# Router logits out of the down projection, one step earlier, with ScalarE's row scaling moved

## The edit

The router's weights, with their mean taken off each column, are applied to the unnormalised rows: since the layer norm takes off the mean and scales, the logits are rstd times (h1 times the centred weights), plus the bias. h1 is the sum of a table row and the down projection, so the table gets 8 more columns (`table_po` rows of 392) and the down weights 8 more (`DE` = 136), both worked out in the setup. `h1_sb` then holds 136 columns, and the logits are the last 8 times `ln_rstd`. The transposes of the normalised rows, their copy and the router's product are gone. The fourth sequence's 136 columns don't fit the bank and go into `OX[1]`, so the residual sum is two instructions and the down projection has to wait for the v copies and gate sums of the step after.

All routing work on a step moves one step ahead (`ppp` becomes `pp` in ranks, top, choice, places and top values' exponential), so that two steps, not three, are routed among the experts' tiles. `schedule` parts stand between head sums 0 and 1 and start one step sooner. `scale_xn` stands at the end of ScalarE's step.

```diff
-    PO = D + INNER
+    DE = D + NE
+    PO = DE + INNER
...
-            wd = mix("wd", [P, KT, D])
+            wd = mix("wd", [P, KT, DE])
...
-        WEIGHTS_IN = 16 * (7 + 2 * KT + 2 * G + 2)
+        WEIGHTS_IN = 16 * (6 + 2 * KT + 2 * G + 1)
...
-        PEELED = 24
+        PEELED = 16
...
+            sp.dma_start(wr[:, :], w_r).then_inc(router_in, 16)
+            sp.dma_start(wd[:, :, 0:D], w_down.rearrange("(k p) n -> p k n", p=P)).then_inc(router_in, 16)
...
+            sp.wait_ge(trouter_kept, 1)
             sp.dma_start(table_po.rearrange("(t p) n -> p t n", p=VR), tpo_sb[:, :, :]).then_inc(table_po_out, 16)
...
+                    pe_.wait_ge(router_in, 32)
+                    pe_.wait_ge(ones_ready, 1)
+                    T.matmul(bank[5][:, 0:NE], ones_pp[:, :], wr[:, :], start=True, stop=True).then_inc(router_summed, 1)
                     pe_.wait_ge(wup_in, 16)
+                    pe_.wait_ge(router_centred, 1)
...
+                T.matmul(bank[4][0:VR, (t - 1) * NE:t * NE], emb_nT[:, (t - 1) % 2, :], wr_centred[:, :], start=True, stop=True)
                 T.matmul(bank[2 + (t - 1) % 2][0:VR, :], emb_nT[:, (t - 1) % 2, :], wup[:, :], start=True, stop=True).then_inc(up_done, 1)
+            for k in range(KT):
+                last = T.transpose(bank[6][:, k * P:(k + 1) * P], wd[:, k, 0:D], ident[:, :])
+            last.then_inc(down_T, 1)
+            pe_.wait_ge(down_T_kept, 1)
+            for k in range(KT):
+                last = T.matmul(bank[5][:, k * NE:(k + 1) * NE], wd_T[:, k, :], wr_centred[:, :], start=True, stop=True)
+            last.then_inc(down_router, 1)
...
                 if not tail:
                     wait(pe_, k_tm_kept, 2, st.next, 1)
+                    if st.n < NSTEP - 2:
+                        wait(pe_, gates_biased, G, st.next.next, G)
+                        wait(pe_, v_kept, G, st.next.next, G)
...
                 for b in range(G):
+                    to = PJ[0][:, b * DE:(b + 1) * DE] if b < G - 1 else OX[1][:, 0:DE]
                     for k in range(KT):
-                        last = T.matmul(PJ[0][:, b * D:(b + 1) * D], y[:, k, b * L:(b + 1) * L], wd[:, k, :], start=k == 0, stop=k == KT - 1)
+                        last = T.matmul(to, y[:, k, b * L:(b + 1) * L], wd[:, k, :], start=k == 0, stop=k == KT - 1)
...
                 wait(pe_, state_kept, G, st.before, b + 1)
+                if b == 0:
+                    wait(pe_, h1_summed, 1, st.prev, 1)
...
                 if b == 0:
                     wait(pe_, k_tm_kept, 2, st, 2)
-                    wait(pe_, h1_summed, 1, st.prev, 1)
...
-                if pp.exists:
-                    turn_xn(pp, None if is_last(st) else nx)
-                attend(st, 3, lambda: route(pp) if pp.exists else None)
+                attend(st, 3)
...
-                if i == 4:
-                    wait(pe_, place_steps, 4, last3[0], 1)
-                    turn_xn(last3[1], to=PJ[1])
                 if i == 6:
-                    route(last3[1])
...
+                    wait(pe_, place_steps, 4, LAST.prev, 1)
+                    rank(LAST)
+                    totals(LAST)
...
+            V.tensor_tensor(tpo_sb[:, :, D:DE], bank[4][0:VR, 0:VT * NE].rearrange("p (t e) -> p t e", e=NE),
+                            spread[:, :].unsqueeze(2).broadcast_to([VR, VT, NE]), ALU.mult).then_inc(trouter_kept, 1)
+            dve.wait_ge(down_T, 1)
+            V.tensor_copy(wd_T[:, :, :], bank[6][:, 0:KT * P].rearrange("p (k n) -> p k n", k=KT)).then_inc(down_T_kept, 1)
+            dve.wait_ge(down_router, 1)
+            V.tensor_copy(wd[:, :, D:DE], bank[5][:, 0:KT * NE].rearrange("p (k e) -> p k e", k=KT)).then_inc(down_router_kept, 1)
...
-                V.tensor_tensor(h1_sb[st.g][:, :, :], PJ[0][:, :].rearrange("p (b d) -> p b d", b=G), po_rows[st.g][:, :, 0:D], ALU.add).then_inc(h1_summed, 1)
+                V.tensor_tensor(h1_sb[st.g][:, 0:G - 1, :], PJ[0][:, 0:(G - 1) * DE].rearrange("p (b d) -> p b d", b=G - 1), po_rows[st.g][:, 0:G - 1, 0:DE], ALU.add)
+                V.tensor_tensor(h1_sb[st.g][:, G - 1, :], OX[1][:, 0:DE], po_rows[st.g][:, G - 1, 0:DE], ALU.add).then_inc(h1_summed, 1)
...
             def keep_logits(st):
-                wait(dve, logits_out, 1, st, 1)
-                V.tensor_tensor(logits[:, :, :], PJ[1][:, 0:G * NE].rearrange("p (b e) -> p b e", b=G), brb[:, :].unsqueeze(1).broadcast_to([P, G, NE]), ALU.add).then_inc(top_steps, 1)
+                wait(dve, ln_scaled, 1, st, 1)
+                V.tensor_tensor(logits[:, :, :], h1_sb[st.g][:, :, D:DE], ln_rstd[:, :].unsqueeze(2).broadcast_to([P, G, NE]), ALU.mult).then_inc(logits_scaled, 1)
+                wait(dve, logits_scaled, 1, st, 1)
+                V.tensor_tensor(logits[:, :, :], logits[:, :, :], brb[:, :].unsqueeze(1).broadcast_to([P, G, NE]), ALU.add).then_inc(top_steps, 1)
...
-                    part = st.n - 2 * CUTS[b + 1] - 3
+                    part = st.n - 2 * CUTS[b + 1] - 2
...
-                if ppp.exists:
-                    find_top(ppp)
+                if pp.exists:
+                    keep_logits(pp)
+                    find_top(pp)
                 if not is_last(st):
                     bias_gates(nx, (2, 3))
...
                 sum_heads(st, 0)
...
+                if pp.exists:
+                    place_tokens(pp)
+                    probabilities(pp)
+                parts(st)
                 sum_heads(st, 1)
...
-                def between():
-                    if pp.exists:
-                        keep_logits(pp)
-                    parts(st)
-                sum_heads(st, 3, between)
+                sum_heads(st, 3)
...
-                if pp.exists:
-                    scale_xn(pp)
-                if not is_last(st):
-                    log_gates(nx)
-                if ppp.exists:
-                    exp_top(ppp)
-                exp_weights(st, range(LATE, NH))
-                if not is_last(st):
-                    exp_rows(nx)
-                if pp.exists:
-                    keep_xn(pp)
...
+                if not is_last(st):
+                    log_gates(nx)
+                if pp.exists:
+                    exp_top(pp)
+                exp_weights(st, range(LATE, NH))
+                if not is_last(st):
+                    exp_rows(nx)
+                if pp.exists:
+                    scale_xn(pp)
...
-                if i == 11:
+                if i == 6:
                     scale_xn(LAST)
...
-                if i == 18:
+                if i == 10:
                     A.preload_act_table_set("natural_log_exp_and_others")
-                    exp_top(LAST.prev)
                     exp_top(LAST)
```

More of the change, by code:

```diff
@@ L168, in build @@
         ident = sb("ident", [P, P])
-        h1_sb = [sb(f"h1_sb{g}", [P, G, D]) for g in range(2)]
+        h1_sb = [sb(f"h1_sb{g}", [P, G, DE]) for g in range(2)]
         ln_stats = sb("ln_stats", [P, G, 6])
@@ L640, in project_qk @@
                         wait(pe_, cols_kept, 1, st, 1)
-                        if st.prev.exists and st.prev.prev.exists:
-                            wait(pe_, xn_T_kept, 1, st.prev.prev.prev, 1)
                     for k in range(KT):
@@ L717, in turn_gates @@
                 wait(pe_, k_tm_kept, 2, st.prev, 2)
-                ranked = st.prev.prev.prev if st.prev.exists and st.prev.prev.exists else st.prev
-                if ranked.exists:
-                    wait(pe_, place_steps, 4, ranked.prev, 1)
+                if st.prev.exists and st.prev.prev.exists:
+                    wait(pe_, place_steps, 4, st.prev.prev.prev, 1)
                 for j in range(2):
@@ L765, in attend @@
                     wait(pe_, sd_ready, NH, st, NH)
-                if between is not None:
-                    between()
                 own(1).then_inc(heads_out, 1)
-            def turn_xn(st, factors=None, to=SC[3]):
-                wait(pe_, xn_ready, 1, st, 1)
-                if factors is not None:
-                    wait(pe_, cols_kept, 1, factors, 1)
-                for b in range(G):
-                    last = T.transpose(to[:, b * L:(b + 1) * L], xn[st.g][:, b, :], ident[:, :])
-                last.then_inc(xn_T, 1)
-            def route(st):
-                wait(pe_, xn_T_kept, 1, st, 1)
-                if not (isinstance(st.c, int) and st.n >= 2 * NC - 3):
-                    wait(pe_, row_steps, 5, st.next.next.next, 1)
-                for b in range(G):
-                    last = T.matmul(PJ[1][:, b * NE:(b + 1) * NE], xnT[:, b * L:(b + 1) * L], wr[:, :], start=True, stop=True)
-                last.then_inc(logits_out, 1)
             def rank(st):
                 wait(pe_, onehot_ready, 1, st, 1)
-                if not (isinstance(st.c, int) and st.n >= 2 * NC - 3):
-                    wait(pe_, k_tm_kept, 2, st.next.next.next, 2)
+                if st.n < NSTEP - 2:
+                    wait(pe_, k_tm_kept, 2, st.next.next, 2)
```

(7 more changed lines are left out.)

145 lines of the change are left out of this document (58 added, 87 removed).

## The computation

```python
h = pe[x]                                           # table of 1250 rows
xl = layernorm(h)
x_up = xl @ W_up.T;  x_mlstm, x_og = split(x_up)    # 256 + 256
x_mlstm = silu(causal_conv4(x_mlstm) + conv_b)
q, k, v, i_pre, f_pre = projections(x_mlstm)        # 8 heads of 32
hh = chunkwise_mlstm(q, k, v, log sigmoid(i_pre), log sigmoid(f_pre))
hh = (hh + skip * x_mlstm) * silu(x_og)
h = h + hh @ W_down.T                               # "h1"
xf = layernorm(h)
logits = xf @ Wr.T + br                             # 8 experts
top2 of softmax(logits); y = sum over the two of p_e * (gelu(xf @ W1_e + b1_e) @ W2_e + b2_e)
h = h + y
```

## Where the time went without the edit

| | us |
|---|---|
| median of three executions | 1758.69 (1757.79 to 1760.94) |
| the profiled execution | 1758.59 |
| its span, first to last instruction | 1756.7 |
| TensorE busy | 1464.5 (83%) |
| VectorE busy | 1336.9 (76%) |
| ScalarE busy | 856.1 (49%) |
| GpSimd busy | 927.1 (53%) |

### Its profile

The page is one execution under the profiler, slowest core; times in us unless marked ns, Lnnn a source line. Parts: engine busy times, 40 slices in busy tenths (PEclk is TensorE's granted clock), DMA queues, the critical chain, the costliest instruction groups (busy, mean ns, idle before and its releaser), DMA issues. The chain is left out here.

```text
span 1756.7 us, 34371 instructions
## 1 busy us (share of the span) xinstructions
PE 1464.5 (83%) x10695; PEld 1223.4 (70%) x10695; DVE 1336.9 (76%) x4332; ACT 856.1 (49%) x2191; POOL 927.1 (53%) x883
## 2 busy tenths in 40 slices
PE   3489899999898899988888998988888899999800
PEld 1267787777776777777666777777777799999700
DVE  5268888888888888888888888888875667777622
ACT  1266655666655556665555565655533444444300
POOL 0243345655544555555444555554462237777776
PEclk8689999999999999999999999999989999999955
DMA  2432233223333323333343333333423457778742
GB/s 80 157 118 92 91 127 116 102 103 113 118 115 121 129 97 103 108 118 108 112 124 120 104 102 103 114 118 122 144 61 106 148 173 236 238 235 242 210 117 82
DMA packets 155800, 225.14 MB, mean 128 GB/s; under 512 B 24255, under 2 KB 132837, under 8 KB 151525
## 3 DMA queue, kind: packets, MB, share of 16 engines
q1 hardware_dynamic: 101669, 125.90, 21.2%
q0 software_dynamic: 30912, 76.07, 15.0%
q10 hardware_dynamic: 23040, 20.98, 3.6%
HBM read 160.29 MB, written 62.58 MB: 127 GB/s over the span
## 5 line engine op out<-in xcount | busy, mean ns | idle before, releaser
L1626 POOL TENSOR_SCALAR_AFFINE_SELECT decay<-decay 128x2048 f32<-128x2048 f32 x64 | 126.9, 2001 | 463.0 <-DMA decay<-stab_dram 463.0
L1638 POOL DMA_INDIRECT slot_in<-xn,slot_i x256 | 268.5, 1049 | 121.9 <-issue 74.0
L1481 ACT ACTIVATE decay<-decay,cols 128x128 f32<-128x128 f32 x1024 | 308.6, 387 | 38.0 <-POOL decay L1626 38.0
L1670 POOL DMA_INDIRECT expert_rows<-slot_out,out_slots x256 | 244.7, 956 | 119.6 <-issue 76.8
L738 PE MATMUL bank<-v,decay 128*128 128x132 f32 x2048 | 288.8, 289 | 15.4 <-DVE decay L1018 15.4
L738 PEld LDWEIGHTS bank<-v,decay 128*128 128x128 f32 x2048 | 261.9, 199 | 20.9 <-DVE decay L1018 18.8
L1559 ACT ACTIVATE hidden<-bank,w_now 128x256 f32<-128x256 f32 x320 | 134.6, 471 | 193.3 <-PE bank L866 147.5
L1018 DVE TENSOR_TENSOR decay<-bank,decay 128x512 f32<-128x512 f32 x256 | 165.0, 685 | 52.3 <-ACT decay L1481 50.3
L866 PE MATMUL bank<-tile_xT,w_now 128*128 128x256 f32 x640 | 168.2, 386 | 6.2 <-DVE tile_xT L1310 5.4
L873 PE MATMUL bank<-w_all,hidden 128*128 x1280 | 170.9, 277 | 2.1 <-ACT hidden L1559 2.1
L1609 POOL DMA_INDIRECT x_rows<-table_x,ids_T x132 | 125.6, 951 | 71.4 <-issue 39.9
(11 more groups left out here) (178 smaller groups left out, 2676.0 us busy)
## 6 DMA issues: line engine op xcount, KB each, us to landing
decay<-stab_dram SPq DMA_DIRECT2D x32, 2048.0 KB, 7.2
tile_rows<-slot_in SPq DMA_DIRECT2D x160, 128.0 KB
slot_out<-tile_out ACTq DMA_DIRECT2D x160, 128.0 KB
h<-h_sb SPq DMA_DIRECT2D x32, 256.0 KB, 2.5
h_again<-h SPq DMA_DIRECT2D x32, 256.0 KB, 3.7
out<-out_rows SPq DMA_DIRECT2D x32, 256.0 KB
slot_in<-zero_rows SPq DMA_DIRECT2D x33, 128.0 KB, 2.7
slot_in<-xn,slot_i POOLq DMA_INDIRECT x256, 2.2
```

What stands on the lines that cost most here:

```text
L1481: last = A.activation(e, e, ACT.Exp, bias=cols[st.g][:, 0, b * NH + h:b * NH + h + 1])
L1638: Q.indirect_dma_start(out=slot_in[:, :], out_offset=bass.IndirectOffsetOnAxis(ap=slot_i[st.g][:, j:j + 1], axis=0), in_=xn[st.g][:, j % G ...
L1670: Q.indirect_dma_start(out=expert_rows[st.n % AHEAD][:, j, :], out_offset=None, in_=slot_out[0:rows, :], in_offset=bass.IndirectOffsetOnAx ...
```

## Timing with the edit

Faster: a run takes 4.2% less time than it did.

The changed kernel takes 1686.5 us (median of four executions, 1684.2 to 1687.8) where the kernel before took 1759.4 in runs taken with it: a ratio of 0.958 (0.957 to 0.960), 73 us less. The forecast was 1690, in a range of 1668 to 1720. The profiled execution has a span of 1682.7 us.

The account below looks back on a forecast made before the run. The bound was a loop through row_stab, broadcast, GpSimd's mask holding VectorE, then normalisation to the next row_stab. Terms -42 + 2 - 24 + 2.5 - 2.5 - 4.5 = -68.5 took 1758.6 to 1690 us, range 1668 to 1720.

Parts of the forecast that it names:

- What ties VectorE to M: Mixer step: line 1072 on VectorE is held by GpSimd's causal mask, ending 0.06 us after the mask's end (M).
- Rival B: The mask does not hold VectorE, so 0.8 us a step saved ahead of its end count too: 1667 us; chance 0.08.
- Scalings, 1.45 us a step: ScalarE's step: without row scalings ahead, logarithm and heads 6 and 7 come 1.45 us earlier; 29 steps, -42 us.
- R to M: From row_stab's end (R) to the causal mask's end (M): store, broadcast, mask; 12.62 us, to stay 12 to 14.
- VectorE's additions, +2: Split residual sum and two logits' instructions on VectorE: +2 us over the kernel, bounds 0 and 20.
- rival A: VectorE is next at once: heads 6 and 7 gain 0.7 instead of 1.45 us; 1712 or 1724 us; chance 0.18.
- Folding inside the mixer, 0: Removed transposes, router product and 0.80 us wait lie between row_stab's end and the mask's end: priced at nothing.
- The stated bound of -23: Router folding in the mixer's steps: the most it could give, 0.8 us a step, -23 us.
- Rival D: Broadcast comes later by what VectorE comes earlier; row_stab's end to mask's end grows to 14.1 us: 1732; chance 0.06.
- Parts, -24: Schedule parts, inside the mask in twelve steps, move between head sums 0 and 1: -24 us, bounds -29 and 0.
- Setup, last step, experts, -4.5 together: Setup's chain to the first gather +2.5 us, last step -2.5, expert stage -4.5.
- Rival C: TensorE cools ahead of the v projection, which takes 7.1 us instead of 4.01: 1780 us, slower; chance 0.06.

Follow-up runs that it names:

- second group: Runs beside the kernel before (1767.1 us): changed kernel repeated 1694.7, with filler copies 1696.8, with denominator in PSUM 1660.0; both moves without folding 1706.8.
- first comparison: The changed kernel against the kernel before, in runs taken together: 1686.5 against 1759.4 us, ratio 0.958.
- b_scale: Kernel before with only the four row scalings moved behind ScalarE's row factors: 1728.6 us against 1763.3, ratio 0.981.
- b_both: Kernel before with row scalings and schedule parts both moved, no folding of the router: 1709.4 us, ratio 0.969.
- b_both_again: Kernel before with both moves and no folding, run a second time: 1706.8 us, ratio 0.966.
- a_again: The changed kernel, unaltered, run again against the kernel before: 1694.7 us, ratio 0.959.
- b_both_shift: Kernel before with both moves, no folding, and 64 identity transposes more on TensorE in the setup: 1703.4 us, ratio 0.966.

## Review

### Why the prediction came out, by its own steps

| term | forecast, us | measured, us |
|---|---|---|
| scalings moved | -42 | -34.7 alone; 34 come back when undone |
| parts moved | -24 | -19.5 alone |
| both | -66 | -53.9 and -60.4; -59.4 with the shifted program (three groups) |
| folding, setup, last step, experts | -2.5 | -12.1 |
| whole | -68.5 | -72.9 |

The last two rows are from the second group and the first comparison. The time is right to 4 us, partly by luck, as two errors of opposite sign met: the moves gave 6 to 12 us less than forecast, the rest some 10 more.

*What ties VectorE to M.* Right, and shown twice: 0.77 us of filler a step cost 2.1 us in all, and the tie undone gave 35. Rival B is out.

*Scalings, 1.45 us a step.* Mechanism right; the size lay inside the stated 1.3 to 1.54, and the regular step shows its lower end: 24.67 to 23.37, 1.30, where gate_s is held by a gather (0.44 us) and the logarithm waits for it, and 1.55 where it is not (23.12 or 23.13, steps 12, 15 and 17). The end of gate_s was in the working, with its held duration of 0.38 in the row; from it the lower end comes out as 751.43 - 750.03 = 1.40, not 1.3, and a value between was taken. In the mean of b_scale M to R gave 1.48, 43 us over 29 steps; 3.5 were lost to R to M (below) and 3.8 behind the last R, which the sum did not have: what causes the latter stays open. The scalings' cover held: TensorE's transposes of xn waited 1.4 us for ScalarE in all, as before.

*VectorE's additions, +2.* Right in kind: the waits that remain are 0.1 to 0.36 for head 7 (rival A is out), and the split residual took 0.58 + 0.29 = 0.87 us against 0.69, 0.18 more where 0.12 was estimated (the working's 0.73 would be only 0.04 more; with a start-up of 0.1 in each of two instructions the same rate gives 0.14). The logits' operations were not held by GpSimd's indirect DMAs in any of 32 calls (179 to 184 ns for line 1101), the assumption behind pricing that at nothing. The same section of that page of the Trainium skill says more than the rule used in the prediction: an instruction with one SBUF input can also take the shared port, in a faster mode that a plain scalar operation can enter; gate_s and ln_var, held at 444 and 1856 ns, agree, and so does its remark, marked there as inferred, that a gather's descriptors need the write side of that port, which an operation with two inputs leaves alone.

*Folding inside the mixer, 0.* Right behind M (23.34 against 23.36), wrong as a whole: the mixer became 4.7 us shorter, by R to M, which the working took for untouched. The stated bound of -23 was not reached in the mixer even with the hold gone: 23.6 us in all, by the profiled spans 19.7 of them in the mixer, and 15 of these behind M.

*R to M.* The step that failed: it was left out of the sum. With the moves it is 0.1 to 0.4 us longer in the mean than in the kernel before, 2 to 11 us over 29 steps; the folding shortens it by 0.25 to 0.5. In the changed kernel the two nearly cancel (13.13 to 13.00), so that the time came out; in the parts of the change they do not. What was missing are pieces of program that run into the store and the broadcast. Of the 0.52 us between b_both and the changed kernel 0.30 lie in the broadcast and 0.22 in the store; between b_both_again and a_again it is 0.06 and 0.19 of 0.25. The changed kernel has two or three broadcasts over 7.6 us in 29 steps (apart from the three beside the stores of zero rows, steps 13, 21 and 29), the one without folding five to eight, the kernel before eight; it has four or five stores that land over 1.55 us behind R, the one without folding eight to eleven. Shifting the program moves both in the kernel without folding; that the folding acts through the places of its pieces is read from the traces, and not tested by itself. One long broadcast of the changed kernel stays open: step 25, 8.98 and 8.79 us in its two profiles, with a 16-KB piece only 7.0 and 6.8 us behind the issue. Rival D said that R to M would grow, and by gathers tied to M; of its 1.45 us it grew by 0.4 at most without the folding, and not at all with it, though R stands as near to the gathers in both, and the late stores are those with a piece of program.

*Parts, -24.* Behind M they gave 21.5; 5.2 were lost to R to M in the kernel that has this edit alone.

*Setup, last step, experts, -4.5 together.* Measured in the first pair of profiles: first R +1.5 (forecast +2.5), last R to end -8.2 (forecast -7): -4.4 up to the first expert tile, -4.1 to the last tile's products, +0.3 behind. The -4.4 did not repeat: from the last R to the first tile there are 56.3 us in the kernel before, 51.9 in the changed one and 56.5 in a_again. Behind the same wait of 2.16 us in the last step the projection of q (line 663) took 3.67 us in the first profile of the changed kernel and 5.37 in a_again, 1.7 of the 4.6 us.

*Rival C* struck one step in the two profiles of the changed kernel, at 6.81 us instead of 4.01: possible, near its price (7.1), and rare.

### What to carry to other kernels

Work taken off an engine counts only outside the stretch in which it is held: here 0.8 us a step were worth nothing behind M until the normalisation's denominator was put into PSUM, and then 0.5; that small edit was worth as much as the largest part of the change. When a term is priced at nothing because it lies under a hold, ask at once what the hold costs. And sum the stretch that the change does not touch as well: a transfer's time can depend on where in the program it falls.

### What the runs showed of the hardware

The DMA view of these profiles has two queues of instructions beside those of data, as shares of the same 16 engines: in b_both q8 brings 16-KB pieces (88, 1.44 MB) and q14 mostly 8-KB ones (91, 0.75 MB). Such a piece lengthens a transfer that it runs into. In b_both, b_both_again and b_both_shift (steps 2 to 30 without 13, 21 and 29) the 2-MB broadcast took 7.4 to 9.2 us, 8.3 in the median, where a 16-KB piece started 0.2 to 5.3 us behind its issue, and 6.6 to 7.5, 7.1 in the median, where no piece did in its first 6 us; the 16-KB store of row_stab landed up to 1.3 us later. 128 more instructions in the setup were enough to change which steps were struck.
